# Five norms between the stages of a decoder, finished in the next stage's program; context keys projected first; two expert pieces ahead of the router

## What was changed

Five attentions (layer 0 both, the one in layer 1's feed-forward part, layer 2 both) return their norm object, unfinished, and the next stage takes it as `prior`. The attention's block then ends with the first half's output product; the second half's transposes and product, the sums, statistics, norms and turns are the first instructions of the next stage's programs. The turn is made by halves of four tiles into one bank, moved by ScalarE in one copy; VectorE takes the first half's norm ahead of the second half's statistics. In a context attention all products of the context come first (six, or twelve in layer 2), then the first half is turned, its queries and scores follow, and the second half is turned only in front of its own queries. The block that filled the values' column of ones is gone; GpSimd fills it inside. In a mixture of experts five matmuls whose result nobody reads come before the first turn, two pieces of the first half come before the second half's turn and the router, and the routing on VectorE begins two steps later, later on with two of its steps to one of the loop. The layer-1 context attention gets only the new order of projections and the fill.

```diff
@@ class Norms
+    def leave(self):
+        self.FRONT, self.TURNED = (4, 6), (0, None, 6, None)
+        return self
+    def front_second(self, pe):
+        if self.front:
+            self.turn_front(pe, 1)
+    def product_second(self, pe):
+        if self.front:
+            pe.wait_ge(self.front_act.sem, self.front_act.at(1))
+        for _ in self.add_up(pe, 1):
+            pass
+    def await_moved(self, eng, half):
+        eng.wait_ge(self.moved.sem, self.moved.at(half + 1))
+    def dve_second(self, dve, heads_done=None):
+        if self.front and self.front.make:
+            self.front.make(dve, self.step, 1).then_inc(self.front_made.up(), 1)
+        self.own_sum(dve, 0)
+        self.own_stats(dve, 0, 0)
+        self.own_sum(dve, 1)
+        self.own_norm(dve, 0, 0)
+        self.own_stats(dve, 0, 1)
+        self.own_norm(dve, 0, 1)
...
@@ row_attention, tensor
-            made, first = 0, 0
+            for pack in loads:
+                pe.wait_ge(c.loaded[pack], 16)
+            if prior:
+                prior.front_second(pe)
+                for n in range(min(2, early)):
+                    project(pe, n)
+                prior.product_second(pe)
+                for n in range(min(2, early), early):
+                    project(pe, n)
+                prior.turn_half(pe, 0)
+                prior.await_moved(pe, 0)
+            made, first = early, 0
...
     def project(pe, n):
+        if prior and n == late:
+            prior.turn_half(pe, 1)
+            prior.await_moved(pe, 1)
...
@@ row_attention, vector
+            if prior:
+                prior.dve_second(dve)
...
@@ cross_attention_8
-    fill(c, v[:, :, :, 8], 1.0)
-    for k in range(4):
-        projections += [context_tile(...), tiles_of(c, wq, c.XT, Q, k, 0, ...)]
+    projections = [context_tile(...) for k in range(4)]
     projections += [natural(...) for b in range(B)]
-    projections += [tiles_of(c, wq, c.XT, Q, k, 1, ...) for k in range(4)]
+    projections += [tiles_of(c, wq, c.XT, Q, k, b, ...) for b in range(B) for k in range(4)]
...
@@ moe, tensor
-            for t in range(NT):
-                last = nc.tensor.matmul(c.bank[7]..., router, ...)
-            last.then_inc(logits_ready.up(), 1)
+            if prior:
+                prior.front_second(pe)
+                prior.product_second(pe)
+                for _ in range(5):
+                    nc.tensor.matmul(c.bank[5][:, :], c.ident_bf[:], c.pick.rearrange("p j m -> p (j m)"), start=True, stop=True)
+                prior.turn_half(pe, 0)
+                prior.await_moved(pe, 0)
             for s in range(N + LAG + 1):
+                if s == FIRST:
+                    if prior:
+                        prior.turn_half(pe, 1)
+                        prior.await_moved(pe, 1)
+                    logits()
                 if s < N:
                     up(s)
...
@@ moe, scalar
+            if prior:
+                prior.move_front(act)
+                prior.move_half(act, 0)
             for s, (half, k) in enumerate(steps):
+                if prior and s == 1:
+                    prior.move_half(act, 1)
-                routing.score(act, s, logits_ready)
+                routing.score(act, s - FIRST, logits_ready)
...
@@ moe, vector
-                if s < LAG - 1:
-                    chosen = next(choice, chosen)
+                if s == FIRST:
+                    dve.wait_ge(logits_ready.sem, logits_ready.at(1))
+                if FIRST <= s < LAG - 1:
+                    for _ in range(2 if FIRST and s > FIRST + 2 else 1):
+                        chosen = next(choice, chosen)
```

More of the change, by code:

```diff
@@ L354, in pe_rest @@
             heads_done(pe, 1)
[L355 to L359, removed]
+        self.front_second(pe)
+        self.product_second(pe)
         for pair in range(NT // 2 if final.turned else 0):
@@ L394, in turn_half, with move_half @@
         last.then_inc(self.turned_ready.up(2), 2)
[L396 to L399, removed]
+    def move_half(self, act, half):
+        scalar = self.c.nc.scalar
+        act.wait_ge(self.turned_ready.sem, self.turned_ready.at(2 * half + 2))
+        for dst, g, b in self.final.turned:
+            d, src = dst[:, half * S:(half + 1) * S], self.c.bank[self.TURNED[2 * half]][:, :]
+            if g is None:
+                last = scalar.copy(d, src)
+            else:
+                last = scalar.activation(d, src, ACT.Identity, bias=0.0 if b is None else b, scale=g)
+        last.then_inc(self.moved.up(), 1)
     def scale(self, i, t):
@@ L567, in _, with row_attention @@
             own.act_rest(act)
-def row_attention(c, key_tiles, dk, queries, keys, vop, scale, Y, mask=None, projections=(), needs=None, finish=None):
+def row_attention(c, key_tiles, dk, queries, keys, vop, scale, Y, mask=None, projections=(), needs=None, finish=None, defer=False,
+                  prior=None, early=0, late=0, ones=None, loads=()):
     nc = c.nc
     finish = finish and finish()
+    if defer:
+        finish.leave()
+    if not prior:
+        early = late = 0
     HB = 2 if dk == 64 else 4
@@ L660, in place @@
         return Y[:, k, b * S:(b + 1) * S]
+    project_banks = [4 + n % 2 if n < early else 2 + n % 4 for n in range(len(projections))]
     def project_bank(n):
         _, rows, cols = projections[n][:3]
-        return c.bank[2 + n % 4][0:rows, 0:cols]
+        return c.bank[project_banks[n]][0:rows, 0:cols]
     def project(pe, n):
         products, _, _, _, after = projections[n]
-        if n >= 4:
-            pe.wait_ge(project_free.sem, project_free.at(n - 3))
+        if prior and n == late:
+            prior.turn_half(pe, 1)
+            prior.await_moved(pe, 1)
+        if project_banks[n] in project_banks[:n]:
+            same = max(m for m in range(n) if project_banks[m] == project_banks[n])
+            pe.wait_ge(project_free.sem, project_free.at(same + 1))
         if after is not None:
@@ L745, in values @@
             pe.wait_ge(cleared.sem, cleared.at(1))
+        if r == 0 and ones is not None:
+            pe.wait_ge(ones_ready.sem, ones_ready.at(1))
         for j in range(HB):
@@ L956, in _ @@
                     next(product, None)
-            if finish:
-                for _ in product:
-                    pass
+            for _ in product:
+                pass
+            if finish and not defer:
                 finish.pe_rest(pe, heads_done)
@@ L963, in _ @@
         def _(act):
+            if prior:
+                prior.move_front(act)
             for n, (_, _, _, empty, _) in enumerate(projections):
+                if prior and n in (early, late):
+                    prior.move_half(act, n == late)
                 act.wait_ge(projected.sem, projected.at(n + 1))
@@ L987, in _ @@
         def _(dve):
-            if turned or halved:
-                nc.vector.memset(OV[:, :] if turned else DEN[:, :], 0.0).then_inc(cleared.up(), 1)
+            if prior:
+                prior.dve_second(dve)
+            clear = lambda: nc.vector.memset(OV[:, :] if turned else DEN[:, :], 0.0).then_inc(cleared.up(), 1)
+            if halved or turned and not prior:
+                clear()
             for u in range(min(lead, NU)):
@@ L993, in _ @@
                     negmax(dve, 0, n)
+            if turned and prior:
+                prior.await_moved(dve, 1)
+                clear()
             move_negmax(dve, 0)
@@ L1021, in _ @@
                 nc.gpsimd.memset(c.RW, 0.0).then_inc(room_cleared.up(), 1)
+            if ones is not None:
+                nc.gpsimd.memset(ones, 1.0).then_inc(ones_ready.up(), 1)
+            if prior:
+                prior.powers(pool)
             for r in range(R if added_up else 0):
@@ L1044, in _ @@
                     masked_ready.up(), 1)
-            if finish:
+            if finish and not defer:
                 finish.powers(pool)
+    return finish if defer else None
 def quantised_half(c, dve, step, src, half):
@@ L1305, in keys @@
         return K[:, k, b * klen:(b + 1) * klen]
-    row_attention(c, key_tiles, 8, lambda b, k: Q[:, k, b * S:(b + 1) * S], keys, vop, scale, c.Y8, projections=projections, needs=needs,
-                  finish=finish)
+    return row_attention(c, key_tiles, 8, lambda b, k: Q[:, k, b * S:(b + 1) * S], keys, vop, scale, c.Y8, **kwargs)
 def block_product(c, aT, bT, dst):
@@ L1354, in _, with cross_attention_8 @@
             c.nc.gpsimd.memset(ap, value)
-def cross_attention_8(c, wq, wk, wv, wo, bq, bk, bv, bo, norm):
+def cross_attention_8(c, wq, wk, wv, wo, bq, bk, bv, bo, norm, **kwargs):
     ctxT = c.m("ctxT")[0:CTX]
@@ L1360, in cross_attention_8, with moe @@
     v = c.VH[0:SK, 0:B * HEADS * 9].rearrange("p (b h e) -> p b h e", b=B, e=9)
-    fill(c, v[:, :, :, 8], 1.0)
     col = lambda bias, k: None if bias is None else bias[:, k:k + 1]
-    projections = []
-    for k in range(4):
```

(89 more changed lines are left out.)

47 lines of the change are left out of this document (27 added, 20 removed).

## What the kernel has to compute

```python
x = _layernorm(x + _L0_attn_ref(x, ...), axis=-1)
x = _layernorm(x + _L0_xattn_ref(x, ctx_512, ...), axis=-1)   # context
x = _layernorm(x + _L0_ffn_ref(x, ...), axis=-1)              # 9 experts
x = _layernorm(x + _L1_attn_ref(x, ...), axis=-1)             # scan
x = _layernorm(x + _L1_xattn_ref(x, ctx_512, ctx_512, ...), axis=-1)
x = _layernorm(x + _L1_ffn_ref(x, ...), axis=-1)              # attention, RMS norm, 8 experts
x = _layernorm(x + _L2_attn_ref(x, ...), axis=-1)
x = _layernorm(x + _L2_xattn_ref(x, ctx_512, ...), axis=-1)   # 16 heads of 64
x = _layernorm(x + _L2_ffn_ref(x, ...), axis=-1)              # 32 experts and a shared one
...                                                           # layer 3

def _L0_xattn_ref(x, z, Wq, Wkv, Wo):
    Q = (x @ Wq.T).reshape(B, xN, NUM_HEADS, HEAD_DIM)
    KV = (z @ Wkv.T).reshape(B, zN, 2, NUM_HEADS, HEAD_DIM)
    attn = jax.nn.softmax(jnp.einsum('bqhd,bkhd->bhqk', Q, K) * SCALE, axis=-1)
    O = jnp.einsum('bhqk,bkhd->bqhd', attn, V).reshape(B, xN, DIM)
    return O @ Wo.T
```

## Baseline

| | us |
|---|---|
| median of 3 runs | 1775.68 |
| lowest and highest run | 1770.76, 1780.23 |
| the profiled execution's own time | 1771.08 |
| its span | 1769.3 |

### Its profile

How to read it: one execution, slowest core, us unless ns; L and a number is a source line. 1 busy time by engine, 2 the same in 40 slices (tenths; PEclk the granted TensorE clock), 3 DMA queues, 4 the chain that set the end, 5 groups by cost and what they waited for, 6 DMA issues and landing times. The chain is left out here.

```text
span 1769.3 us, 22383 instructions
## 1 busy us (share of the span) xinstructions
PE 1502.1 (85%) x8366; PEld 710.8 (40%) x8366; DVE 1062.0 (60%) x2620; ACT 645.5 (36%) x939; POOL 220.7 (12%) x231
## 2 busy tenths in 40 slices
PE   2997889986777999998989998988988589996885
PEld 2232344444533444454433333363436323344343
DVE  6797454458946777754445962646455647745354
ACT  3464432224334033324424663422221245552431
POOL 3000010000001534431000000010000103331000
PEclk9898789997989899998988998988986679997797
DMA  5000000021000100000020000000010000000000
GB/s 208 1 1 1 1 1 0 1 85 55 1 1 1 48 1 1 1 1 1 1 105 1 1 1 1 1 1 1 0 71 1 1 0 2 1 2 1 1 1 12
DMA packets 4076, 27.17 MB, mean 15 GB/s; under 512 B 384, under 2 KB 2432, under 8 KB 2944
## 3 DMA queue, kind: packets, MB, share of 16 engines
q1 hardware_dynamic: 2912, 25.22, 3.6%
q10 hardware_dynamic: 1056, 0.52, 0.1%
HBM read 25.21 MB, written 0.52 MB: 15 GB/s over the span
## 5 line engine op out<-in xcount | busy, mean ns | idle before, releaser
L837 DVE TENSOR_REDUCE maxima<-banks 128x1 f32<-128x512 f32 (+4 forms) x640 | 363.1, 604 | 111.1 <-PE banks L686 104.3
L981 ACT ACTIVATE big<-banks 128x1024 f32<-128x1024 f32 (+2 forms) x320 | 294.3, 960 | 265.1 <-PE banks L729 93.9
L714 PE MATMUL banks<-big 32*128 32x512 f32 (+6 forms) x1280 | 232.5, 613 | 17.2 <-DVE big L858 12.9
L686 PE MATMUL banks<-big 32*128 32x77 bf16 (+6 forms) x1024 | 158.6, 297 | 23.2 <-ACT big L238 6.1
L1502 DVE TENSOR_TENSOR big<-big,banks 128x512 f32<-128x512 f32 (+1 forms) x116 | 79.8, 688 | 153.0 <-PE banks L1415 147.7
L750 PE MATMUL banks<-big,v_heads 128*9 128x512 f32 (+7 forms) x1024 | 159.6, 569 | 6.3 <-ACT heads_out L897 3.2
L509 POOL TENSOR_TENSOR rstd<-mean_var,minus_half 128x4 f32<-128x4 f32 x34 | 35.7, 1050 | 1030.4 <-DVE mean_var L430 1030.4
L1477 ACT ACTIVATE big<-banks 128x512 f32<-128x512 f32 (+1 forms) x116 | 69.1, 596 | 180.1 <-PE banks L1414 180.0
L686 PEld LDWEIGHTS banks<-big 32*128 32x128 bf16 (+1 forms) x1024 | 57.1, 97 | 182.0 <-DVE maxima L837 93.5
L1445 PE MATMUL banks<-big,moe_weights 128*128 128x512 f32 (+1 forms) x232 | 118.9, 598 | 3.0 <-ACT big L1485 2.6
L714 PEld LDWEIGHTS banks<-big 32*128 32x128 f32 (+3 forms) x1280 | 72.9, 178 | 70.2 <-ACT big L981 23.7
(11 more groups left out here) (419 smaller groups left out, 2223.1 us busy)
## 6 DMA issues: line engine op xcount, KB each, us to landing
moe_weights<-in_moe SPq DMA_DIRECT2D x1, 4864.0 KB, 14.5
moe_weights<-in_moe SPq DMA_DIRECT2D x1, 4768.0 KB, 22.8
moe_weights<-in_moe SPq DMA_DIRECT2D x1, 3264.0 KB, 10.5
moe_weights<-in_l3x SPq DMA_DIRECT2D x1, 3072.0 KB, 10.0
late_weights<-in_l2x SPq DMA_DIRECT2D x1, 2048.0 KB, 8.0
moe_weights<-in_l SPq DMA_DIRECT2D x1, 1234.0 KB, 13.1
rows<-in_rows SPq DMA_DIRECT2D x1, 1152.0 KB, 8.1
late_weights<-in_turned SPq DMA_DIRECT2D x1, 1152.0 KB, 17.5
```

The costliest lines, as they stand in the source:

```text
L686: last = nc.tensor.matmul(RING[n % NR][:, x * klen:x * klen + last_key(t)], q[rows, t * P:(t + 1) * P], ks[rows, 0:last_key(t)], start=Tru ...
L714: last = nc.tensor.matmul(SC[pair % 2][0:size, j % 2, n0:S], ks[rows, i * P:i * P + size], q[rows, n0:S], start=True, stop=turned)
L837: nc.vector.tensor_reduce(dst, src, AX_X, ALU.max).then_inc(ring_free.up(), 1)
L981: nc.scalar.activation(E[pair % NEP][0:size, :, n0:S], SC[pair % 2][0:size, :, n0:S], ACT.Exp, scale=scale).then_inc(exp_ready.up(), 1)
```

## On the chip

New time over old: 0.9827, so faster.

The changed kernel takes 1745.64 us (median of 6 runs, 1742.98 to 1747.52), the kernel before 1776.01 us (median of 6, 1770.7 to 1780.73). The ratio is 0.9827, 95% interval 0.9805 to 0.9848: faster by 1.7%, or 30.4 us, twice the 15 us forecast, and outside the range. The two profiled executions, 1771.08 and 1745.67 us, have spans of 1769.3 and 1743.9 us, so the traces account for 25.4 us; the rest is that the profiled execution of before lies at the fast end of its runs.

A forecast was written before the change was run, and what follows sets the result against it. The prediction took the norm's chain, not an engine's work, to bound the five boundaries. Gains of 8 + 4.5 + 0.5 + 3 = 16 us, less 1 us, made 15 us of 1775.7: 1761 us, range 1747 to 1774.

The forecast's parts named there:

- what the forecast said of the boundaries: At the five boundaries the norm's chain binds, not an engine's work; TensorE waits for VectorE and its clock falls.
- The mixtures: Three mixtures of experts: 1 us gained in each, as only the two pieces' multiplications leave the routing's stretch.
- the sentence that the logits come no earlier: Mixtures: the router's 16 matmuls, 3.59 us, come behind the second half's turn and two pieces, so logits arrive no earlier.
- Layer 2's context attention: Twelve context products, some 8 us, under the norm's wait: 5 us idle filled, 3 us from the clock, 8 us gained.
- Layer 0's context attention: Quantising on VectorE lengthens the chain; six context products fill some of it: 4.5 us gained.
- Layer 1's: Layer 1's context attention loses a block of one fill: 0.5 us gained.
- The way to the other side: Mixtures: routing not through at the eighth piece, TensorE stands some 4 us in each, context attentions under half: 1780 us.
- The 1 us for hand-overs by halves: Cost taken off the summed gains for longer hand-overs by halves: 1 us.

## Afterwards

### Why the prediction was wrong

The main cause of the 30.4 us: TensorE is kept at work through the norms, by products that need no norm and by products and pieces that moved next to it, and so both fills waits and keeps its clock. By the two traces, TensorE's busy time fell by 15.9 of the 25.4 us of span, with 15 matmuls more to run. The clock alone was measured: the kernel before with matmuls that nobody reads in the waits of the five norms, and nothing moved, took 1764.4 us against 1772.4 of the kernel before beside it, and in its five places gained 13.4 of the 27.2 us that the change gains there (one profiled execution each). So in the five places about half comes with the clock alone, and the rest by the new order: waits filled or shortened. Of the whole kernel's gain the unread matmuls reached 8.0 us; in their profiled execution layer 1's context attention, whose code is the same, ran 7.2 us longer at a low clock, and why it did is open.

- The direction was right, and so was what the forecast said of the boundaries: the chain of the norm, not an engine's work, bound them, and TensorE rested in it (2.81 us in one wait in layer 2) and ran behind it at a granted clock of 0.50.
- The mixtures, forecast at 1 us each, 3 together, measured 3.2, 3.7 and 3.3, 10.3 together: the term that was most mis-sized. The step that failed is the sentence that the logits come no earlier and only the two pieces' multiplications leave the routing's stretch, so nothing more could come. In layer 2 the logits are indeed no earlier, 21.0 us behind the attention's last divide against 19.9 (the router's 16 matmuls take 1.97 us and not 3.59, the granted clock from that divide on went from 0.80 to 1.00). But from the end of the router to the turned routing weights, on which TensorE waits, pass 20.0 us and not 23.8: VectorE's routing had waited 2.8 us in it for TensorE's first pieces, and the forecast put that wait at nothing (the two multiplications, 1.2 us, it had). Two pieces are now done ahead, and the next run at full clock. With unread matmuls alone and nothing moved the stretch took 23.6 us; with the new order but the first pieces behind the router in part at the low clock, as two kernels had it, 21.5. So by these some 1.5 us of the 3.8 hang on the clock and the rest on the order. In the three mixtures together, unread matmuls alone gained 7.2 of the 10.3 (2.9, 2.8 and 1.5). I had priced the clock in the context attentions only.
- Layer 2's context attention, forecast at 8 us as 5 of filled waits and 3 of clock, measured 10.2, but the other way round: with the context's products put back between the query tiles it took 113.7 us (before 114.1, after 103.9), and with unread matmuls in the same waits 108.1, so of the 9.8 between them 5.6 are clock and 4.2 filled waits. Before, the low clock lasted through about 12 us of projections, and I counted only the first tiles.
- Layer 0's context attention, forecast at 4.5 us, measured 6.7: 2.5 from leaving the norm, 4.2 from the context's products ahead. How these 4.2 split isn't shown: with unread matmuls in the waits instead, the clock held through the waits and fell behind them, and nothing was gained. Layer 1's, forecast at 0.5 us for the dropped block, measured 1.4; nothing was run on it.
- The way to the other side, a routing that isn't through at the eighth piece, is real and old in layer 2: TensorE waited 7.05 us there before and waits 8.17 now, 1.1 us more, not 4 in each mixture. Its pieces are done earlier; the weights themselves come 3.0 us sooner, counted from the norm's first power. In layers 0 and 1 that wait is at most 1.1 us.
- The 1 us for hand-overs by halves wasn't measured by itself. One effect that I hadn't listed is GpSimd's fill beside the second half's norm: 3.59 us for instructions that take 1.11, in layer 0, and 2.65 in layer 2. It lies beside the two pieces on TensorE, which doesn't wait for it.
- The range, 1747 to 1774 us, held neither the median of 1745.6 nor most of the runs. It would have had to hold a clock that gives back 13 us and not 3. About 5 us of the measured difference are in no trace, since the profiled execution of the kernel before was one of its fast ones.

### What to carry to other kernels

Price a rest of TensorE twice: by its length, and by what runs at half the clock behind it, read from the profile as the difference of busy time for the same matmuls. Products whose operands have been ready for long (keys and values of a fixed context) belong in the wait for a norm. A few unread matmuls in the wait, with nothing moved, tell cheaply how much of such a gain is the clock, place by place; where the clock falls behind them all the same, as in layer 0, they tell nothing. And where an engine's chain takes in another's results on its way, as the routing does with the pieces, look for its waits inside the chain: 2.8 us of 23.8 lay there. A change that claims the clock needs the granted clock of every run beside its time, as the same code can fall in one run and hold in the next.

### What the runs showed of the hardware

The granted clock has two levels here (0.50 and 1.00 in windows wholly in one, 1.2 and 2.4 GHz), and runs of one kernel differ with it. The kernel without the five unread matmuls took 1742.4 us at a mean clock of 0.913 and 1753.3 to 1754.4 at 0.906. The trace of one of the slower ones shows the clock fall at about 1057 us, in the middle of the context's products (from 1049 to 1060 us TensorE was busy 10.33 of 11, with no rest over 0.7), and stay low to about 1074 us; the changed kernel held 1.00 through the same instructions. The Trainium skill, TensorE: Matmul & The Clock Gate (Part 1: The HAM clock gate), states that the low clock is the default and that activity releases it, and that the number of matmuls at the low clock varies between runs of one kernel. The traces agree with the second, with 7.0 us between two executions of one piece of code. With the first they agree only in part: with unread matmuls and nothing moved, TensorE was busy 9.22 and 9.13 us of two stretches of 10 us one behind the other, and its granted clock was 0.50 and 0.60.

A copy on GpSimd holds up VectorE, and not the other way round: four norm instructions of VectorE took 3.59 us beside a GpSimd copy of 2.82 us and 2.65 beside one of 1.89, and 1.11 without one, while the copies took 2.82 and 1.89 us beside an idle VectorE too. The Trainium skill, GPSIMD Engine Reference (8. Key points), states that GpSimd shares its SBUF interfaces with VectorE, with contention for VectorE instructions that use two ports or two inputs in SBUF. The rows agree that there is contention; which of the two cases this is, they don't show.
